# Graph attention layer: the first three edge tiles are prepared ahead of the last two adjacency tiles' lists

## The diff under test

The prefix of the first 42 tiles and the split of the first six tiles' values stand some steps earlier among the last scans. Tile 0's one-hot is made before the last two scans, in a buffer of its own, and its expansion goes to three banks of PSUM that are free by then. The expansions of tiles 1 and 2, their copies and their indices follow before the edge loop; the decode of tiles 46 and 47 comes after the index of tile 1, and the prefix of the last six tiles and the split of the other 42 move into step 1 of the edge loop. ScalarE computes the distances of tiles 1 and 2 ahead of the last copy of h. The gather buffers are no longer cleared: the table gets one more row, written at the start of the kernel, with h of 0 and s2 of -1e30, and the padding of the first three tiles fetches it. The diff is cut; one level of indentation is left out, and so are declarations and the tensors' asserts.

```diff
@@ -63,7 +64,8 @@
-expand_ps = psum[:, 0:BANKS, :]
+expand_ps = [psum[:, k, :] for k in range(BANKS)]
+first_expand_ps = [psum[:, k, :] for k in (2, 4, 5)]
 sum_ps = [psum[:, 4:6, :], psum[:, 6:8, :]]
...
@@ -237,7 +240,7 @@
 EARLY = T - UNROLL
-DEGREE_READY, DIAG_READY = (1, 11), 22
+DEGREE_READY, DIAG_READY = (1, 19), 12
@@ -310,7 +313,7 @@
     sp.wait_ge(hn_done, T)
-    sp.wait_ge(gath_zeroed, 3)
+    sp.wait_ge(mask_done, T)
     for b in range(3):
@@ -362,6 +365,10 @@
     nc.gpsimd.memset(s2_top[:], -BIG).then_inc(pool_const, 1)
+    nc.gpsimd.memset(row_sb[0:1, 0, 0:HF], 0.0).then_inc(blank_made, 1)
+    nc.gpsimd.memset(row_sb[0:1, 0, HF:ROW], NEVER).then_inc(blank_made, 1)
+    pool.wait_ge(blank_made, 2)
+    pool.dma_start(table[N:N + 1, :], row_sb[0:1, 0, :]).then_inc(blank_stored, 16)
@@ -389,13 +396,9 @@
             pool.dma_start(rows(table, t - 1), row_sb[:, b, :]).then_inc(row_stored[b], 16)
-        if not has(-3) and has(0):
-            pool.wait_ge(mask_done, t + 1)
-            nc.gpsimd.memset(gath[r % 3], 0.0).then_inc(gath_zeroed, 1)
     each_tile(pool, store_row, 1)
-    pool.wait_ge(gath_zeroed, 3)
+    pool.wait_ge(mask_done, T)
     for b in range(3):
@@ -408,7 +411,7 @@
                 gath[r % 3][:, c, :], None, table, bass.IndirectOffsetOnAxis(index[:, r % 2, c:c + 1], 0),
-                bounds_check=N - 1, oob_is_err=False).then_inc(gathered[r % 3], 16)
+                bounds_check=N - 1 if has(3) else N, oob_is_err=False).then_inc(gathered[r % 3], 16)
     each_tile(pool, gather, 0)
@@ -420,27 +423,26 @@
-    def copy_expanded(t, r, used):
+    def copy_expanded(t, r, used, first=False):
         if used:
-            act.wait_ge(aggregated, t - 2)
-        full, left = CHUNKS // GROUP, CHUNKS % GROUP
-        wide = lambda ap: ap.rearrange("p g (c w) -> p g c w", w=EXPW)
-        last = nc.scalar.copy(row_of[r % 3][:, 0:full * GROUP, :].rearrange("p (g c) w -> p g c w", g=full),
-                              wide(expand_ps[:, 0:full, 0:GROUP * EXPW]))
-        if left:
-            last = nc.scalar.copy(row_of[r % 3][:, full * GROUP:CHUNKS, :],
-                                  wide(expand_ps[:, full:full + 1, 0:left * EXPW])[:, 0])
+            if not first:
+                act.wait_ge(aggregated, t - 2)
+            last = nc.scalar.copy(row_of[r % 3].rearrange("p (g c) w -> p g c w", g=BANKS),
+                                  psum[:, 0:BANKS, 0:GROUP * EXPW].rearrange("p g (c w) -> p g c w", w=EXPW))
+        else:
+            for k in range(BANKS):
+                last = nc.scalar.copy(row_of[r % 3][:, k * GROUP:(k + 1) * GROUP, :],
+                                      first_expand_ps[k][:, 0:GROUP * EXPW].rearrange("p (c w) -> p c w", w=EXPW))
         last.then_inc(row_of_done, 1)
-            act.wait_ge(middle_ready, 1)
-            distances(0, 0, False)
             distances(1, 1, False)
+            distances(2, 2, True)
         if has(0):
@@ -468,6 +470,8 @@
             to = (r - 1) % 3
+            if not has(2):
+                act.wait_ge(blank_stored, 16)
             if has(4):
@@ -476,6 +480,10 @@
                            h_ps[b][:, :, 0:HALF]).then_inc(h_copied, 1)
+        if has(-3) and not has(-4):
+            act.wait_ge(middle_ready, 1)
+            distances(0, 0, False)
@@ -483,9 +491,9 @@
     copy_expanded(0, 0, False)
-    distances(2, 2, True)
+    copy_expanded(1, 1, True, True)
     distances(3, 3, True)
-    act.wait_ge(middle_ready, 2)
+    copy_expanded(2, 2, True, True)
     act.wait_ge(own_score_done, 1)
@@ -510,13 +518,15 @@
                 weigh(b, c)
-        if has(-1):
-            copy_expanded(t + 1, r + 1, has(2))
+        if has(-1) and has(2):
+            copy_expanded(t + 1, r + 1, True)
         if has(1):
             weigh((r - 1) % 3, OWN)
+        if has(UNROLL - 1) and not has(UNROLL):
+            act.wait_ge(middle_ready, 2)
         if has(-4):
@@ -744,15 +754,11 @@
         t = UNROLL * i + r
-        if not has(-1) and has(0):
-            dve.wait_ge(listed, EARLY // PAIR)
-            link(nc.vector.tensor_copy(degree_b[:, 0:EARLY], degree[:, 0:EARLY]))
-            assert prepped[0] == DEGREE_READY[0]
-        if not has(0):
-            dve.wait_ge(prep_pe, 1)
-            place(0, EARLY, turned_ps[0][:, 0:EARLY])
+        if not has(-3) and has(-2):
+            dve.wait_ge(h_copied, UNROLL)
             split(0, UNROLL)
-            dve.wait_ge(words_packed, T)
+        if not has(-2) and has(-1):
             choose(0, 0, False)
@@ -762,13 +768,21 @@
             scan(t - 1, b, words_ps[b])
-            if b == 1:
+            if b == 1 and has(0):
                 decode(t - 2)
                                     ALU.max).then_inc(s2_maxed, 1)
+        if has(-5) and not has(-6):
+            dve.wait_ge(listed, EARLY // PAIR)
+            link(nc.vector.tensor_copy(degree_b[:, 0:EARLY], degree[:, 0:EARLY]))
+            assert prepped[0] == DEGREE_READY[0]
+        if has(-4) and not has(-5):
+            dve.wait_ge(prep_pe, 1)
+            place(0, EARLY, turned_ps[0][:, 0:EARLY])
@@ -806,9 +820,15 @@
             choose(t + 3, r + 3, True)
-        if has(-1):
+        if has(-1) and has(2):
             used = (gathered[(r - 1) % 3], landed(i, r, 1, 3, 16 * CHUNKS)) if has(1) else None
             select(t + 1, r + 1, used)
+        if has(1) and not has(2):
+            dve.wait_ge(prep_pe, 4)
+            place(EARLY, T, bank[7][:, 0:T - EARLY])
+            dve.wait_ge(h_copied, T)
+            split(UNROLL, T)
         if has(2):
@@ -844,20 +864,15 @@
     choose(1, 1, False)
-    dve.wait_ge(listed, T // PAIR)
-    link(nc.vector.tensor_copy(degree_b[:, EARLY:T], degree[:, EARLY:T]))
-    assert prepped[0] == DEGREE_READY[1]
-    choose(2, 2, True)
-    dve.wait_ge(prep_pe, 3)
-    place(EARLY, T, bank[5][:, 0:T - EARLY])
-    dve.wait_ge(h_copied, T)
-    split(UNROLL, T)
-    link(nc.vector.tensor_reduce(s2_max1[:], bank[4][0:H, 0:P], AX_X, ALU.max))
+    dve.wait_ge(prep_pe, 2)
+    link(nc.vector.tensor_reduce(s2_max1[:], bank[6][0:H, 0:P], AX_X, ALU.max))
     link(nc.vector.tensor_scalar(s2_diag[:], ident[0:H, 0:H], s2_max1[:], None, ALU.mult))
     assert prepped[0] == DIAG_READY
-    dve.wait_ge(prep_pe, 4)
-    link(nc.vector.tensor_copy(s2_max[:], bank[6][:, 0:H]))
+    choose(2, 2, True)
+    select(1, 1, None)
+    dve.wait_ge(prep_pe, 3)
+    link(nc.vector.tensor_copy(s2_max[:], bank[6][:, P:P + H]))
@@ -869,10 +884,15 @@
     nc.vector.tensor_tensor(own_z[:], own_zl[:], own_topl[:], ALU.subtract).then_inc(own_score_done, 1)
+    decode(T - PAIR)
     link(nc.vector.tensor_scalar(present[:], absent[:], -1.0, 1.0, ALU.mult, ALU.add))
                             ALU.mult).then_inc(own_prob_done, 1)
+    dve.wait_ge(listed, T // PAIR)
+    link(nc.vector.tensor_copy(degree_b[:, EARLY:T], degree[:, EARLY:T]))
+    assert prepped[0] == DEGREE_READY[1]
+    select(2, 2, (gathered[0], 16 * CHUNKS))
     each_tile(dve, edge_step, 3)
...
@@ -998,10 +1018,12 @@
                 pe.wait_ge(hn_t_done, t - 1)
+            if has(-3) and not has(-4):
+                pe.wait_ge(middle_ready, 1)
             for k in range(KT):
             last.then_inc(hn_turned, 1)
-            if not has(-1):
+            if has(-4) and not has(-5):
@@ -1033,7 +1055,7 @@
             one_hot = pick[r % 2][:, c * P:(c + 1) * P]
-            to = expand_ps[:, c // GROUP, (c % GROUP) * EXPW:(c % GROUP + 1) * EXPW]
+            to = (expand_ps if used else first_expand_ps)[c // GROUP][:, (c % GROUP) * EXPW:(c % GROUP + 1) * EXPW]
             nc.tensor.matmul(to[:, 0:P], one_hot, ident_b[:], start=True, stop=True)
@@ -1046,6 +1068,8 @@
         t = UNROLL * i + r
+        if has(UNROLL - 2) and not has(UNROLL - 1):
+            pe.wait_ge(prep_ready, 2)
         if has(1):
@@ -1067,28 +1091,27 @@
             last.then_inc(aggregated, 1)
-        elif has(-2):
-            expand(t + 2, r + 2, True)
     pe.wait_ge(prep_ready, 1)
+    pe.wait_ge(h_copied, T - 1)
+    expand(0, 0, False)
     pe.wait_ge(words_read, T)
-    expand(0, 0, False)
+    expand(1, 1, True)
+    pe.wait_ge(h_copied, T)
     pe.wait_ge(s2_maxed, T)
-    nc.tensor.transpose(bank[4][0:H, 0:P], s2_top[:], ident[:]).then_inc(prep_pe, 1)
-    expand(1, 1, True)
+    nc.tensor.transpose(bank[6][0:H, 0:P], s2_top[:], ident[:]).then_inc(prep_pe, 1)
+    pe.wait_ge(prep_step, DIAG_READY)
+    nc.tensor.matmul(bank[6][:, P:P + H], ones_f[0:H, :], s2_diag[:], start=True, stop=True).then_inc(prep_pe, 1)
+    expand(2, 2, True)
     pe.wait_ge(prep_step, DEGREE_READY[1])
-    nc.tensor.matmul(bank[5][:, 0:T - EARLY], before[:], degree_b[:, EARLY:T], start=True,
+    nc.tensor.matmul(bank[7][:, 0:T - EARLY], before[:], degree_b[:, EARLY:T], start=True,
                      stop=True).then_inc(prep_pe, 1)
-    pe.wait_ge(prep_step, DIAG_READY)
```

(38 more changed lines are left out.)

## The program it belongs to

```python
h = jnp.maximum(_layernorm(x, axis=-1), 0.0)
# the layer, 8 heads of 64
h = jnp.einsum('ni,hif->hnf', h, W)
s1 = jnp.einsum('hnf,hf->hn', h, a1)
s2 = jnp.einsum('hnf,hf->hn', h, a2)
scores = jax.nn.leaky_relu(s1[:, :, None] + s2[:, None, :], negative_slope=0.2)
scores = jnp.where(adj[None] > 0, scores, -9e15)
att = jax.nn.softmax(scores, axis=-1)
out = jnp.einsum('hnm,hmf->hnf', att, h)
x = x + jax.nn.elu(jnp.transpose(out, (1, 0, 2)).reshape(6144, 512))
```

## Where the time went without the edit

| what | value |
|---|---|
| time, median of 3 | 1075.33 us |
| profiled execution: its own time, and its span | 1074.05 us, 1072.4 us |
| busy: TensorE, VectorE, ScalarE, GpSimd | 76%, 76%, 78%, 46% |
| last adjacency mask on ScalarE | 439.81 to 445.13 us |
| clearing one gather buffer on GpSimd (three times) | 4.45 us |
| first indirect gather, last indirect gather | 466.05 us, 1044.34 us |
| from issue to landing of a table row tile: least, median | 2.3 us, 4.9 us |

### Its profile

How to read it: one execution, slowest core, us unless ns; L and a number is a source line. 1 busy time by engine, 2 the same in 40 slices (tenths; PEclk the granted TensorE clock), 3 DMA queues, 4 the chain that set the end, 5 groups by cost and what they waited for, 6 DMA issues and landing times.

```text
span 1072.4 us, 19158 instructions
## 1 busy us (share of the span) xinstructions
PE 815.4 (76%) x5385; PEld 644.2 (60%) x5385; DVE 819.1 (76%) x2299; ACT 838.6 (78%) x1923; POOL 489.1 (46%) x504
## 2 busy tenths in 40 slices
PE   0677776777677677628989879898889899888884
PEld 0455444444445445426777767787778777777773
DVE  5588888888888888875777677777877787777764
ACT  0988888888888888636888778887879788878873
POOL 1000000000000000547777777777777777777770
PEclk9998889888988988858999999999989989999997
DMA  9899999999999999346788788878887787788871
GB/s 312 342 414 417 415 416 417 417 417 417 416 416 417 417 416 417 151 140 194 231 246 247 237 247 259 244 238 240 254 231 248 242 252 247 242 250 244 244 236 60
DMA packets 95941, 319.18 MB, mean 298 GB/s; under 512 B 18651, under 2 KB 18651, under 8 KB 95904
## 3 DMA queue, kind: packets, MB, share of 16 engines
q1 hardware_dynamic: 57504, 202.92, 49.0%
q0 software_dynamic: 38400, 115.83, 35.8%
HBM read 305.33 MB, written 25.36 MB: 308 GB/s over the span
## 4 chain that ended last, share of the span: by engine, by line
issue 29%; DMA 26%; POOL 23%; DVE 10%; ACT 5%; PE 3%; SPq 1%; POOLq 1%; ACTq 0%; DVEq 0%
POOL adj_sb L409 23%; DMA adj_sb<-in_adj 22%; DMA adj_sb<-node_table,index 3%; DVE adj_sb L780 2%; ACT mask L461 2%; ACT hn L450 1%; PE psum L1065 1%; DMA x_sb<-in_x 1%; PE psum L1067 1%; ACT row_sb L477 1%; DMA a_sb<-in_L_gnn_a 1%; ACT hn_t L466 1%; POOLq L409 1%; DVE hn L573 1%; DVE w_sb L577 1%
## 5 line engine op out<-in xcount | busy, mean ns | idle before, releaser
L409 POOL DMA_INDIRECT adj_sb<-node_table,index x432 | 444.8, 1030 | 144.6 <-issue 132.3
L1065 PE MATMUL psum<-adj_sb,mask 128*128 128x256 f32 x864 | 276.8, 403 | 73.3 <-DVE adj_sb L780 73.2
L461 ACT ACTIVATE mask<-adj_sb 128x6144 bf16<-128x6144 int32 x48 | 255.6, 5325 | 59.0 <-DMA adj_sb<-in_adj 58.9
L495 ACT ACTIVATE adj_sb<-adj_sb 128x64 f32<-128x64 f32 x1152 | 285.2, 336 | 1.6
L1067 PE MATMUL psum<-adj_sb,mask 128*128 128x264 f32 x864 | 273.8, 400 | 0.0
L1065 PEld LDWEIGHTS psum<-adj_sb,mask 128*128 128x128 f32 x864 | 165.1, 199 | 113.9 <-DVE adj_sb L780 60.8
L993 PE MATMUL psum<-w_sb,hn_t 128*128 128x264 f32 x768 | 218.1, 445 | 0.0
L391 POOL DMA_DIRECT2D node_table<-row_sb x48 | 26.2, 546 | 410.8 <-ACT row_sb L477 410.8
L780 DVE TENSOR_TENSOR adj_sb<-adj_sb,psum 128x1024 f32<-128x1024 f32 x144 | 192.8, 1394 | 16.1 <-ACT psum L507 16.1
L993 PEld LDWEIGHTS psum<-w_sb,hn_t 128*128 128x128 f32 x768 | 166.3, 223 | 59.7 <-issue 25.1
L1067 PEld LDWEIGHTS psum<-adj_sb,mask 128*128 128x128 f32 x864 | 171.6, 199 | 25.5
(11 more groups left out here) (149 smaller groups left out, 1293.3 us busy)
## 6 DMA issues: line engine op xcount, KB each, us to landing
adj_sb<-in_adj SPq DMA_DIRECT2D x48, 3072.0 KB, 18.3
x_sb<-in_x SPq DMA_DIRECT2D x96, 256.0 KB, 10.6
node_table<-row_sb POOLq DMA_DIRECT2D x48, 260.0 KB, 6.1
adj_sb<-node_table SPq DMA_DIRECT2D x48, 256.0 KB, 4.3
out<-out_sb SPq DMA_DIRECT2D x48, 256.0 KB, 3.7
adj_sb<-node_table,index POOLq DMA_INDIRECT x432
w_sb<-in_L_gnn_W SPq DMA_DIRECT2D x8, 128.0 KB, 3.5
a_sb<-in_L_gnn_a SPq DMA_DIRECT2D x2, 256.0 KB, 6.5
```

The costliest lines, as they stand in the source:

```text
L409: nc.gpsimd.indirect_dma_start(gath[r % 3][:, c, :], None, table, bass.IndirectOffsetOnAxis(index[:, r % 2, c:c + 1], 0), bounds_check=N - ...
L461: nc.scalar.activation(mask[:, r % 2, :], adj_sb[:, r % 3, :], ACT.Relu, accum_out=adj_sum[:, bass.ds(t, 1)]).then_inc(mask_done, 1)
L495: last = nc.scalar.mul(piece, piece, gath[b][:, c, HF + head:HF + head + 1])
L1065: nc.tensor.matmul(to[:, 0, 0:HALF], one_hot, gath[b][:, c, 0:HALF], start=(c == 0), stop=(c == OWN))
```

## Timing with the edit

The edit saved 1.3% of the run time.

The changed kernel took 1060.54 us (median of 4 runs, 1058.25 to 1064.52) against 1075.26 us; the ratio is 0.9867 (0.9837 to 0.9897). That is 14.3 and 12.0 us at 1075.3 us. The profiled execution took 1058.25 us, its span is 1056.5 us.

What follows compares the result with a forecast made beforehand. GpSimd's unbroken run of gathers was taken to set the end: first gather 9.9 us earlier plus 3.1 us of the gap before tile 1, sum 13.0, 1075.3 - 13.0 = 1062.3; expected 1062.5 us, range 1060 to 1067.

Steps and rivals of the forecast that it cites:

- The bound: After the adjacency stretch: GpSimd's 432 gathers of 1030 ns set the end; time falls as their unbroken run begins earlier.
- The path to the first gather: End of the adjacency stretch: products 450.1, expansion and copies 453.6, select 455.1, GpSimd's start 456.2; 9.9 us earlier.
- somewhat over 1.37: Before tile 0's select: three smaller copies of the expansion together take somewhat over the 1.37 us of one, until 453.6.
- The gap before tile 1: GpSimd's 3.41 us wait for tile 1's index: index due near 461, GpSimd free near 468.5, so 3.1 us go.
- pay for: VectorE, last scans: removing the memsets (2.90 us operation beside one, later 0.17) pays for the prefix and split moved there.
- The decode behind the index: VectorE: decode moves behind the first gathers; before its own run, putting it back was expected to cost 4.0 us, about 1064.5.
- The thin margin: Edge loop: tile 3's index should come near 491, about 1 us before it is needed, the thinnest margin.
- The way to slower: Last products held up 5 us, tile 3's index late, blank row costing three tiles 3 us each: about 1078 us; slower 0.03.

Runs made afterwards that it cites:

- the second trace of the change: The changed kernel unaltered, measured once more beside the one with half clears and the kernel before: 1062.74 us, ratio 0.9888 (0.9851 to 0.9926).

## Review

### Why the prediction was right, and what it weighed too lightly

**The bound was right.** It said that GpSimd's gathers set the end and that the time falls by as much as their unbroken run begins earlier. The traces bear this out: counted from the last adjacency mask, tile 1's first gather came 41.90 us later before the change and 27.82 after it, 14.08 us earlier, and the kernel became 12.0 to 14.3 us faster (ratios 0.9888 and 0.9867). The run of gathers from there to the last has no gap above 0.92 us in any of the eight traces. It is not equally long in all: 562.6 us before, 564.3 and 566.6 in the two traces of the change, 563.9 to 565.7 in the others, so the gain passes to the end only to within these 4 us. With tile 1's index alone put off, a gap of 7.49 us opened and the run shifted by 7.13 us; from tile 1's first gather to the last one it then took 564.5 us, so nothing came back beyond that spread, and by the ratios this kernel was 3.8 to 6.0 us slower than the changed one.

**The path to the first gather was right to a microsecond.** It was to run over the last products, the expansion, its three copies and `select` to 456.2 us, with the last mask at 439.81, so 16.4 us behind it; measured 15.67. The three copies took 1.49 us ("somewhat over 1.37"), and VectorE waited 1.68 us for them. The gap before tile 1 fell from 3.41 us to the usual 0.31. These two terms, forecast at 9.9 and 3.1 us, were 10.6 and 3.5 by the traces; the time, 1062.5 forecast, was 1060.54 and 1062.74.

**The clears were mis-sized.** The prediction named one VectorE operation of 2.90 us beside a clear and let the removal of the clears merely "pay for" the prefix and the split that moved in among the last scans. It carries much more. With the buffers still cleared in the new order the kernel took 1070.20 us, ratio 0.9958; in the old order without clears 1069.92 us, ratio 0.9960. The forecast time held all the same: its path, over the last products and the expansion, was worked out with no clear on it, as is so once they are gone, and their size did not enter the sum.

By the traces the new order alone brings tile 1 forward by 6.4 us, the missing clears alone by 4.6, and both together by 14.1: 3.1 us exist only in company. By the ratios it is 4.5, 4.3 and 12.0 to 14.3 us. The main cause of the measured time is therefore both at once. The indices of tiles 0 and 1 no longer wait for the list work of the last tiles (with the decode alone put back ahead of tile 0's index tile 1's first gather came 4.1 us later, with tile 1's index alone put off 7.1), and VectorE is no longer held beside GpSimd's clears. The new order without the second leaves 7.7 us of the 14.1 unmade, the missing clears without the first 9.5.

**How a clear costs.** GpSimd cleared for 4.45 us three times. In the new order the one-hot, the decode's first operation and the marks of the list met a clear each and took 2.53, 4.90 and 3.39 us for 0.51, 0.19 and 0.19, each ending 0.05 to 0.3 us after its clear. Clears of half the columns (2.29 us each) held none of them and cost nothing visible; two ended before the next of these operations and one 0.05 us after the one-hot had begun. Tile 0's index stood 14.38 us behind the mask, 14.39 without clears, 22.06 with whole ones. It had been expected, after the prediction and before this run, that the new order would hide the clears to within 1 us; that fell, as it had counted 1.5 to 3 us for one held operation and not 9.9 for three.

The Trainium skill, page "SBUF — State Buffer", section "SBUF: two separate sides", says that VectorE and GpSimd share one pair of ports under an exclusive lock: of a VectorE operation in a two-port mode and a GpSimd operation, the one that starts first holds it for the whole instruction while the other blocks. The traces agree that held operations end with the clear (443.53 against 443.48 us) and that searches go on inside it; the one that ended at 443.53, though, was recorded as starting before the clear, at 438.63 against 439.03. By the same section of the Trainium skill an operation with two SBUF inputs is held only against a GpSimd operation that reads SBUF; beside a half clear (439.43 to 441.71), which only writes, a product of two such tensors at 440.08 took its usual 0.31 us. The Trainium skill, page "VectorE: DVE Perf Modes", section "The perf-mode tier table", lists copies and operations with a scalar at twice the base rate in fp32 and four times in bf16, operations on two tensors at one and two. The operations held here are of the first kind, but not all of that kind were held: two such operations on 72 columns, at 439.57 inside that half clear, took 0.48 us together, as without a clear.

**The decode behind the index was worth what was computed.** Put back ahead of tile 0's index, the decode (5.7 us of VectorE) delayed the first gather by 3.85 us, since it first fills the 1.68 us wait; the kernel took 1065.07 us, by the ratios 2.4 to 4.6 us more than the changed one.

**The thin margin held.** Tile 3's index was forecast about 1 us before its need. It was written at 488.76 + 0.42 = 489.18 us, and tile 3's first gather followed at 490.81, the usual 0.30 us behind the gather before it. Where GpSimd did wait for an index, it began 0.9 to 1.1 us after that was written (474.66 to 475.54, 453.21 to 454.32), so 0.5 to 0.7 us were left; in the second trace of the change, with 489.82 and 492.47, it was 1.5 to 1.8.

**The way to slower did not come.** The first stretch was not held up by the prefix and split inside it (products end 10.3 us after the last mask starts, before and after), and the blank row's fetches cost nothing visible: tile 0's nine gathers took 12.3 us from first start to last end both before and with the blank row in the old order.

### What to carry to other kernels

When one engine works through a long run without gaps, count from that run's first item: each microsecond ahead of it, or in a gap behind it, goes through to the end, here to within the 4 us by which the run itself varied, and work that the first items don't need belongs behind them. An idle engine's housekeeping is not free: look for operations of a neighbour that take many times their usual duration and end together with it, and ask again after every reordering, since another operation may stand there next. A cost that comes from two instructions meeting is not proportional to either; halving one can remove it whole.

### What the runs showed beyond that

The last 28 us of this kernel vary with the clock of TensorE. From the last gather's start to the end of the span it took 28.06 us before, 25.74 in the first trace of the change and 27.64 in the second. The windows of 4 us from 6 us after the last gather (columns: us, busy time of TensorE, its weight loads, VectorE, ScalarE, GpSimd, then TensorE's granted clock) show, for the kernel before:

```profile
1050.30:1054.30 4.00, 2.36 (x6) 1.92 (x7) 3.73 (x3) 3.96 (x18) 0.00 (x0) 0.50 0.00 0
1054.30:1058.30 4.00, 4.00 (x14) 3.25 (x13) 2.62 (x7) 3.63 (x13) 0.00 (x0) 0.65 0.00 0
```

and for the changed kernel's first trace:

```profile
1036.80:1040.80 4.00, 2.52 (x12) 2.23 (x13) 3.89 (x3) 3.97 (x19) 0.00 (x0) 1.00 0.00 0
1040.80:1044.80 4.00, 4.00 (x20) 3.48 (x19) 2.46 (x7) 3.47 (x12) 0.00 (x0) 1.00 0.00 0
```

The last tile's sums ran at 0.50 and 0.65 (the lower level, 1.2 GHz, and a mixture) in the kernel before and at 1.00 (2.4 GHz) in this trace of the change; in its second trace it was 0.71 and 0.86. Over all eight traces this end took 24.9 to 25.7 us where those windows show 1.00, and 27.6 to 28.9 where they show less. What decides between the two stays open: with tile 1's index put off, TensorE had been busy for 4.15 us of the 6 before, and the windows show 0.56 and 0.58; in the first trace of the change it had been 4.08 of 6, with 1.00.

About 2 us of the 15.9 between the two profiled spans are this, and not the change. The 15.9 are made up of 14.1 from the earlier run, 1.2 from a mask that began earlier (438.65 against 439.81) and 2.3 from the end, less 1.7 by which the run of gathers was longer (564.3 against 562.6 us). The two traces of the change differ in their spans by 5.3 us in the same way: 2.3 from the run of gathers, 1.9 from the end and 1.05 from the mask. The eight runs of the change lay between 1058.17 and 1064.52 us. What lengthens single gathers from 1.00 to 1.2 or 1.7 us was not looked into.

Also open is why the 4.90 us operation was held from 438.63 on, 0.4 us before its clear began. GpSimd was issuing the store of a table row then (438.50, 0.54 us), but the store alone does not hold it: in the kernel before, the same operation began at 66.94, 0.11 us after such a store with no clear behind it, and took 0.19 us, and in the old order without clears the `reach` operation at 445.51 took 0.19 inside the store at 445.35.
